# Two edits to a two-layer attention and mixture-of-experts kernel: the nesting of the overflow jobs' branches, and the row count of the first layer's down matmuls

## The chip, the cores and the metric

One core of one Trainium2 chip. The metric is the device time of one execution in microseconds (us), the median of several runs.

## The reference, cut to what matters

Input `x` is 256 tokens of 192 channels. Two layers run one after the other; each is attention and then a mixture of 8 experts, top 2 of 8 per token:

```python
x = x + L0_attention(ln(x))                       # 12 heads, relative positions
t = t + (ln(t) + sum_e w_e * (silu(n @ gate_e.T) * (n @ up_e.T)) @ down_e.T)   # n = ln(t)
x = x + L1_attention(ln(x))
t = t + sum_e w_e * (relu(n @ w1_e.T + b1_e) @ w2_e.T + b2_e)
```

The hidden sizes of the eight experts of layer 0 are 432, 528, 624, 752, 896, 1088, 1312 and 1584; those of layer 1 are all 768. Everything is float32.

## The kernel before, in words

**Slots.** Each expert gets 96 slots (`SLOTS`) for its tokens. The main pass of a layer computes all 8 experts at once: the 128 output partitions of TensorE are split into four quarters of 32 (`q` = 0 to 3, `QUADS`). Quarters 0 to 2 hold the three thirds of one "wide" expert's slots, quarter 3 holds a third of a "narrow" expert's. `WIDE[0]` is experts 1, 2, 3, 4, 5, 7 in this order; `NARROW[0]` is 0, 0, 0, 6, 6, 6 (each third in turn). An expert's hidden layer is cut into blocks of 128: `TILES0` is 4, 5, 5, 6, 7, 9, 11, 13. So each quarter walks a stream of 45 blocks, and a "macro" takes 4 columns of the stream (12 macros, the last with one column).

**One macro on TensorE** is, in this order: `first_upper` (L1398, gate and up products over channels 0 to 127, tiles of 128 rows by 32 columns), `turn_hidden` (L1426 in layer 0, L1435 in layer 1: transposes of the hidden values of the macro before, tile 128 by 128), `turn_weighted` (L1364) or `combine_main` (L1373), both 128 by 128, `first_lower` (L1413, the other 64 channels, tiles of 64 rows by 32 columns), `down_main` (L1453) of the macro before. `down_main` walks the columns; in each it issues four matmuls, one for each quarter, into the quarter's own 32 partitions of one PSUM bank. The contraction runs over the 128 rows of the block. Where the last block of an expert has fewer than 128 real hidden units, the weights below them are zeros that the host padded in, so all 128 rows count.

**Heights of tiles.**
**Jobs.** A token beyond slot 96 of its expert in layer 1 goes to a "job", an extra pass over one expert (L1329, L1331, L1333 and L1344 on TensorE, L919 and L933 on VectorE). VectorE counts the jobs at run time and stores the number (0 to `JOBS` = 5). SyncE, ScalarE, VectorE and TensorE each read it and branch in `jobs` (L405 to L426), which is called with `body(k)` = the k-th job and `otherwise(k)` = what ends the layer when there are k jobs. `otherwise(k)` is, for k > 0: on TensorE `combine_job(k - 1)` (L1352: four matmul instructions, after a wait for VectorE's L919); on VectorE two waits (`no_more`), behind which the output adds L1086 follow; on SyncE and ScalarE nothing. `tail` is VectorE's last macro, and nothing elsewhere.

The code of an If is laid out in memory in the order written: the body of the If, then the body of the Else. Branches to branches go straight to the last target. Float32 matmuls are two LDWEIGHTS and two MATMUL instructions each on TensorE. The whole second layer stands inside a further If (L1583), whose Else holds a second copy of it, so the end of TensorE's program is thousands of instructions behind the jobs that are run here.

Of the kernel before, what the change touches and what calls it, by code (L numbers as in the profile page):

```python
# [12 lines left out]
P = 128  # L13
# [10 lines left out]
C = 192  # L24
# [19 lines left out]
HID0 = [432, 528, 624, 752, 896, 1088, 1312, 1584]  # L44
# [9 lines left out]
UNIT = 32  # L54
# [27 lines left out]
def metaformer_kernel(nc, x_in, weights_hi, weights_lo, weights_mid, params, rel_in, const_in, experts0, experts1,  # L82
                      bias1_in, bias1_slots, bias2_in, out):
    with ExitStack() as ctx:
        def sb(name, shape, dtype=F32):
            return ctx.enter_context(nc.sbuf_tensor(name, [P] + shape, dtype))
# [5 lines left out]
        w0 = sb("w0", [OFF0[E]])  # L92
# [66 lines left out]
        hT = hT_room.rearrange("p (b s) -> p b s", b=TILES1)  # L159
# [123 lines left out]
        tiles_of = (TILES0, [TILES1] * E)  # L283
# [11 lines left out]
        def expert_of(layer, q, i):  # L295
            return (WIDE, NARROW)[part_of(q)][layer][i]
# [5 lines left out]
        def blocks_of(layer, q, m):  # L302

            return stream_of[layer][part_of(q)][MACRO[layer] * m:MACRO[layer] * (m + 1)]
# [27 lines left out]
        def y_bank_of(layer, i):  # L332
            return bank[5 + (i % 2 if layer == 0 else 0)]
# [71 lines left out]
        def jobs(eng, body, otherwise, tail=lambda: None):  # L405

            eng.wait_ge(jobs_ready, 1)
            number = eng.value_load(job_regs[0:1, 0:1], min_val=0, max_val=JOBS)

            def rest(k):  # L410
                if k == JOBS:
                    otherwise(k)
                    return
                with eng.If(number < k + 1):
                    otherwise(k)
                with eng.Else():
                    body(k)
                    rest(k + 1)

            with eng.If(number > 0):  # L420
                tail()
                body(0)
                rest(1)
            with eng.Else():
                tail()
                otherwise(0)  # L426

        def job_tokens(k):

# [31 lines left out]
        def _(sp):  # L461
# [22 lines left out]
            def load_job(k):  # L484
# [6 lines left out]
                sp.dma_start(w0[:, at:at + SIZE1], experts1[:, bass.ds(expert, 1), :].rearrange("p e c -> p (e c)")).then_inc(job_landed[k], 16)  # L491

            jobs(sp, load_job, lambda k: None)
            sp.wait_ge(x_ready, 4)
            sp.dma_start(out.rearrange("(t p) c -> p t c", p=P), x[:]).then_inc(out_landed, 16)
# [63 lines left out]
        def _(act):  # L559
# [73 lines left out]
            for layer in range(2):  # L633
# [59 lines left out]
                if layer == 1:  # L693
                    main_macros(1, range(MACROS[1]))
                    jobs(act, lambda k: stream(1, job_sems, steps_of(1, k)), lambda k: None)
                else:
                    main_macros(0, range(BEFORE_TAIL[0]))
                    most = largest_count(act)
                    with act.If(most > SLOTS):
                        main_macros(0, range(BEFORE_TAIL[0], MACROS[0]))  # L700
                        extra_passes(act, most, lambda i, e: stream(0, over[i], steps_of(0, e)),
                                     lambda i, e: [(over[i]["silu_ready"], len(steps_of(0, e)))])
                    with act.Else():
                        main_macros(0, range(BEFORE_TAIL[0], MACROS[0]))
                    load_table(ACT.Exp)

        @block.vector
        def _(dve):
# [308 lines left out]
            def experts(layer):  # L1017
# [25 lines left out]
                if layer == 0:  # L1043
                    most = largest_count(dve)
                    with dve.If(most > SLOTS):
                        tail()
                        dve.wait_ge(main[0]["combined"], GROUPS)
                        extra_passes(dve, most, extra, skipped)
                    with dve.Else():
                        tail()  # L1050
                        dve.wait_ge(main[0]["combined"], GROUPS)
                else:
                    def job(k):
                        if k == 0:
                            dve.wait_ge(main[1]["combined"], GROUPS - 1)
                        else:
                            pick_job(k)
                            copy_job(k)
                        stream(1, job_sems, steps_of(1, k))

                    def no_more(k):
                        if k > 0:
                            dve.wait_ge(job_sems["combined"], k)
                        dve.wait_ge(main[1]["combined"], GROUPS)

                    jobs(dve, job, no_more, tail)
# [22 lines left out]
        def _(pe):  # L1089
# [348 lines left out]
            def down_main(layer, m):  # L1438

                sems = main[layer]  # L1440
                pe.wait_ge(sems["hT_act"], m + 1)
                count = len(blocks_of(layer, 0, m))
                for col in range(count):
                    if layer == 1 and col == STEPS1:
                        pe.wait_ge(sems["hT_vec"], m + 1)
                    for q in range(QUADS):
                        i, b = blocks_of(layer, q, m)[col]
                        e = expert_of(layer, q, i)
                        again = i - 1 if layer == 0 else i
                        if b == 0 and q in (0, UNITS) and again > 0:  # L1450
                            pe.wait_ge(sems["wide_ready" if q == 0 else "narrow_ready"], again)
                        at = BEGIN[layer][e] + (3 * HID0[e] if layer == 0 else HID1 + HALF1) + b * C
                        last = nc.tensor.matmul(y_bank_of(layer, i)[UNIT * q:UNIT * (q + 1), 0:C], hT[:, col, UNIT * q:UNIT * (q + 1)],  # L1453
                                                w0[:, at:at + C], start=b == 0, stop=b + 1 == tiles_of[layer][e],
                                                tile_position=(0, UNIT * q), skip_group_check=True)
                last.then_inc(sems["down_done"], 1)

            def experts(layer):
# [12 lines left out]
                for m in range(MACROS[layer]):  # L1471
                    first_upper(layer, m)
                    if m > 0:
                        turn_hidden(layer, m - 1)
                    if m == 1:
                        pe.wait_ge(place_ready, layer + 1)
                        pe.wait_ge(counts_ready, layer + 1)
                    if 1 <= m <= 3:
                        turn_weighted(layer, m - 1)
                    if m == 4:  # L1480
                        pe.wait_ge(weightedT_ready, 3 * (layer + 1))
                        if layer == 1:
                            pe.wait_ge(combT_ready, 1)
                            pe.wait_ge(bias_landed, 48)
                            for t in range(TT):
                                nc.tensor.matmul(bank[4][:, t * C:(t + 1) * C], combT[0:E, t * P:(t + 1) * P], bias2[0:E, :],
                                                 start=t == 0, stop=False, skip_group_check=True)
                    for i in range(GROUPS):
                        if combined_at(layer, i) == m:
                            combine_main(layer, i)  # L1490
                    first_lower(layer, m)
                    if m > 0:
                        down_main(layer, m - 1)
                    if layer == 1 and m == MACROS[1] - 1:
                        gather_job(0)
                m = MACROS[layer]
                turn_hidden(layer, m - 1)
                for i in range(GROUPS):
                    if combined_at(layer, i) == m:
                        combine_main(layer, i)  # L1500
                down_main(layer, m - 1)
                if layer == 0:
                    combine_main(0, GROUPS - 1)
# [165 lines left out]
```

## Time and profile before

| what | us |
|---|---|
| median of 3 runs (215.47 to 217.16) | 217.03 |
| the profiled execution, its time | 217.16 |
| the profiled execution, its span, first to last instruction | 215.4 |
| TensorE busy | 199.9 |
| VectorE busy | 102.5 |
| ScalarE busy | 64.1 |
| GpSimd busy | 40.0 |

The span is what the views of the trace cover; 1.8 us of the time lie around it. PE is TensorE's matmuls, PEld its weight loads, DVE is VectorE, ACT ScalarE, POOL GpSimd, SP SyncE. A name with a q at its end (PEldq, DVEq) is an instruction that only the engine's sequencer handles, a branch for instance. L1453 is line 1453 of the kernel. A float32 matmul counts as two MATMUL rows.

### The profile page before, as it was taken

To read this page: it belongs to the slowest core of one execution; us is meant where nothing else is said; L and a number is where in the kernel's file an instruction comes from. 1 tells how busy PE (TensorE), PEld (TensorE's weight loads), DVE (VectorE), ACT (ScalarE), POOL (GpSimd) and SP (SyncE) were. 2 spreads that over 40 slices of the span, in tenths; PEclk is the share of its full clock that TensorE was granted. 3 is DMA by queue.
4 is the path that set the end of the run, shared out by engine and by line. 5 is a ranking of instruction groups with operands and counts; after the bars stand their busy time and mean duration, and the time that the engine had idled before them with its cause. 6 is when DMAs were issued, how large, how long until landed. Compare 5 with 4: busy or idle time off the path is not lost.

```text
span 215.4 us, 5413 instructions
## 1 busy us (share of the span) xinstructions
PE 199.9 (93%) x2291; PEld 139.2 (65%) x2291; DVE 102.5 (48%) x285; ACT 64.1 (30%) x146; POOL 40.0 (19%) x64
## 2 busy tenths in 40 slices
PE   7899999989899999999999789988898999999992
PEld 7789987657646546635545488755577455575881
DVE  0433387755933331121111422887559379755431
ACT  2232148734522222222222322678432100000010
POOL 1512030001798000000000010300015990000000
PEclk9999999999999999999999879999999999999999
DMA  6999999980400000000000099999300000320001
GB/s 207 374 427 443 429 418 441 449 361 4 170 3 3 3 0 3 0 3 3 0 8 3 10 356 448 414 421 426 125 0 3 3 3 0 111 114 0 3 0 41
DMA packets 4989, 33.55 MB, mean 156 GB/s; under 512 B 664, under 2 KB 2144, under 8 KB 2656
## 3 DMA queue, kind: packets, MB, share of 16 engines
q1 hardware_dynamic: 4384, 32.37, 36.9%
q10 hardware_dynamic: 576, 0.79, 1.2%
q8 instruction: 19, 0.31, 0.6%
q14 instruction: 10, 0.08, 0.1%
HBM read 32.95 MB, written 0.20 MB: 154 GB/s over the span
## 4 chain that ended last, share of the span: by engine, by line
PE 80%; DVE 7%; issue 5%; ACT 2%; DMA 2%; POOL 2%; DVEq 0%; POOLq 0%; ACTq 0%
PE bank L1453 13%; PE bank L1398 13%; PE bank L1413 7%; PE bank L1094 7%; PE bank L1201 5%; PE bank L1373 4%; PE bank L1162 4%; PE bank L1186 3%; PE bank L1426 3%; PE bank L1316 3%; PE bank L1213 3%; PE bank L1126 3%; PE bank L1435 2%; DMA x<-x_dram 2%; PE bank L1364 1%
## 5 line engine op out<-in xcount | busy, mean ns | idle before, releaser
L1094 PE MATMUL bank<-ones 128*128 128x128 f32 x196 | 29.6, 309 | 1.9 <-POOL ones L502 1.4
L1453 PE MATMUL bank<-w,scratch 128*32 128x192 f32 x648 | 30.1, 329 | 0.7 <-ACT scratch L590 0.7
L1398 PE MATMUL bank<-w,scratch 128*32 128x512 f32 (+3 forms) x332 | 30.6, 492 | 0.0
L1094 PEld LDWEIGHTS bank<-ones 128*128 128x128 f32 x196 | 27.4, 221 | 3.0 <-POOL ones L502 1.4
L1453 PEld LDWEIGHTS bank<-w,scratch 128*32 128x32 f32 x648 | 19.1, 109 | 15.4 <-issue 7.1
L891 DVE TENSOR_TENSOR scratch<-scratch,bank 128x512 f32<-128x512 f32 (+1 forms) x12 | 7.9, 655 | 37.1 <-ACT scratch L599 37.1
L666 ACT ACTIVATE scratch<-bank,neg_max 128x256 f32<-128x256 f32 x48 | 19.7, 480 | 14.1 <-DVE neg_max L785 13.9
L555 POOL TENSOR_SCALAR scratch<-const,place,gate 128x96 f32<-128x96 f32 x32 | 22.1, 706 | 0.5 <-issue 0.4
L510 POOL TENSOR_TENSOR rstd<-var_eps,minus_half 128x2 f32<-128x2 f32 x4 | 2.8, 710 | 103.9 <-DVE var_eps L736 103.9
L1398 PEld LDWEIGHTS bank<-w,scratch 128*32 128x32 f32 x332 | 11.2, 110 | 11.3 <-issue 8.9
L1413 PE MATMUL bank<-w,scratch 64*32 64x512 f32 (+3 forms) x332 | 17.8, 497 | 0.0
L785 DVE TENSOR_REDUCE neg_max<-bank 128x2 f32<-128x512 f32 x24 | 15.7, 683 | 3.1 <-PE bank L1186 3.1
L1201 PE MATMUL bank<-const,scratch 128*128 128x128 f32 x96 | 15.1, 284 | 2.0 <-ACT scratch L666 0.8
L590 ACT COPY scratch<-bank 128x512 f32<-128x512 f32 (+1 forms) x12 | 6.7, 560 | 32.9 <-PE bank L1426 32.9
L1201 PEld LDWEIGHTS bank<-const,scratch 128*128 128x128 f32 x96 | 10.1, 141 | 6.6 <-ACT scratch L666 4.9
L879 DVE COPY scratch<-bank 32x192 f32<-32x192 f32 (+1 forms) x24 | 8.6, 359 | 8.7 <-PE bank L1453 7.9
L791 DVE COPY scratch<-bank 128x512 f32<-128x512 f32 x16 | 11.0, 685 | 3.2 <-PE bank L1201 3.2
L592 ACT ACTIVATE scratch<-bank 128x384 f32<-128x384 f32 x6 | 2.9, 492 | 31.8 <-PE bank L1435 31.8
L599 ACT ACTIVATE scratch<-bank 128x512 f32<-128x512 f32 (+1 forms) x12 | 6.9, 571 | 13.0 <-PE bank L1413 13.0
L1373 PE MATMUL bank<-scratch 128*128 128x192 f32 x48 | 9.5, 332 | 1.0 <-DVE scratch L879 1.0
L1316 PE MATMUL bank<-parts 128*128 128x384 f32 (+1 forms) x40 | 8.3, 341 | 2.0 <-POOL parts L534 1.8
L1426 PEld LDWEIGHTS bank<-const,scratch 128*128 128x128 f32 x45 | 4.7, 141 | 7.2 <-issue 6.6
(177 smaller groups left out, 265.4 us busy)
## 6 DMA issues: line engine op xcount, KB each, us to landing
w<-experts_dram SPq DMA_DIRECT2D x9, 1152.0 KB, 16.9
w<-experts_dram SPq DMA_DIRECT2D x1, 3624.0 KB, 41.6
w<-experts_dram SPq DMA_DIRECT2D x1, 3024.0 KB, 23.8
w<-experts_dram SPq DMA_DIRECT2D x1, 2496.0 KB, 33.6
w<-bias_slots_dram SPq DMA_DIRECT2D x1, 2304.0 KB
w<-experts_dram SPq DMA_DIRECT2D x1, 2016.0 KB, 28.1
w<-experts_dram SPq DMA_DIRECT2D x1, 1704.0 KB, 17.1
w<-experts_dram SPq DMA_DIRECT2D x1, 1416.0 KB, 12.6
```

What stands on the lines that cost most here:

```text
L555: nc.gpsimd.tensor_scalar(to, of, place[:, t, e:e + 1], gate[:, t, e:e + 1], ALU.is_equal, ALU.mult).then_inc(weighted_ready, 1)
L666: nc.scalar.activation(probs[:, h % HB, t, :], bank[h % HB][:, t * TOK:(t + 1) * TOK], ACT.Exp, bias=neg_max[:, h, t:t + 1]).then_inc(prob ...
L785: nc.vector.tensor_reduce(neg_max[:, h, :], bank[h % HB][:].rearrange("p (t k) -> p t k", t=TT), AX_X, ALU.max, negate=True).then_inc(max_ ...
L791: nc.vector.tensor_copy(probsT[:, head % TRING], bank[4 + head % 2][:]).then_inc(probsT_vec, 1)
L1094: nc.tensor.matmul(bank[b][:, 0:P], ones[:], ones[:], start=True, stop=True)
L1201: last = nc.tensor.transpose(bank[4 + head % 2][:, at:at + P], probs[:, h % HB, t, k * P:(k + 1) * P], ident)
L1316: last = nc.tensor.matmul(out_ap, part[:, t, c * P:(c + 1) * P], tokens(t), start=i == 0 and t == 0, stop=i == 1 and t == TT - 1)
L1373: ins = nc.tensor.matmul(bank[4][:, t * C:(t + 1) * C], weightedT[:, i, t * P:(t + 1) * P], y_out[:, i % 3, :], start=layer == 0 and i == ...
L1398: nc.tensor.matmul(first_bank(m, which)[rows, to:to + wide], xe_hi[:, e, tokens_at(q, i)], w0[:, at:at + wide], start=col == 0, stop=False ...
L1413: last = nc.tensor.matmul(first_bank(m, which)[rows, to:to + wide], xe_lo[part, e, tokens_at(q, i)], w0[part, at:at + wide], start=False, ...
L1426: last = nc.tensor.transpose(bank[7][:, b * P:(b + 1) * P], gated[:, b * P:(b + 1) * P], ident)
L1453: last = nc.tensor.matmul(y_bank_of(layer, i)[UNIT * q:UNIT * (q + 1), 0:C], hT[:, col, UNIT * q:UNIT * (q + 1)], w0[:, at:at + C], start= ...
```

## The change

The recursion in `jobs` now begins at k = 0, and each level is an If on `number > k` whose body is the job and whose Else is `otherwise(k)`. Before, levels 1 to 4 were an If on `number < k + 1` with `otherwise(k)` in its body and the job in its Else. Level 0 is as it was. And `down_main` gives the matmuls of layer 0 only the real rows of each block.

```diff
+++ jobs
@@
                 if k == JOBS:
                     otherwise(k)
                     return
-                with eng.If(number < k + 1):
-                    otherwise(k)
-                with eng.Else():
+                with eng.If(number > k):
+                    if k == 0:
+                        tail()
                     body(k)
                     rest(k + 1)
-
-            with eng.If(number > 0):
-                tail()
-                body(0)
-                rest(1)
-            with eng.Else():
-                tail()
-                otherwise(0)
+                with eng.Else():
+                    if k == 0:
+                        tail()
+                    otherwise(k)
+
+            rest(0)
+++ down_main
@@
+                        k = min(P, HID0[e] - b * P) if layer == 0 else P
                         at = BEGIN[layer][e] + (3 * HID0[e] if layer == 0 else HID1 + HALF1) + b * C
-                        last = nc.tensor.matmul(y_bank_of(layer, i)[UNIT * q:UNIT * (q + 1), 0:C], hT[:, col, UNIT * q:UNIT * (q + 1)],
-                                                w0[:, at:at + C], start=b == 0, stop=b + 1 == tiles_of[layer][e],
+                        last = nc.tensor.matmul(y_bank_of(layer, i)[UNIT * q:UNIT * (q + 1), 0:C], hT[0:k, col, UNIT * q:UNIT * (q + 1)],
+                                                w0[0:k, at:at + C], start=b == 0, stop=b + 1 == tiles_of[layer][e],
                                                 tile_position=(0, UNIT * q), skip_group_check=True)
```

## Rows read from the trace of the kernel before

**Rows 1.** The page: busy time by engine, and slices of TensorE and its clock.
```profile
PE 199.9 (93%) x2291; PEld 139.2 (65%) x2291; DVE 102.5 (48%) x285; ACT 64.1 (30%) x146; POOL 40.0 (19%) x64
...
PE   7899999989899999999999789988898999999992
...
PEclk9999999999999999999999879999999999999999
```
**Rows 2.** The chain of waits from 60 to 125 us: start us, us, what.
```profile
82.67 1.02 PE bank L1413 x16
83.69 1.44 PE bank L1453 x32
...
86.91 0.59 PE bank L1426 x4
87.50 0.65 PE bank L1373 x4
...
92.95 1.02 PE bank L1413 x16
93.97 1.44 PE bank L1453 x32
95.41 1.72 PE bank L1398 x16
97.13 0.59 PE bank L1426 x4
```
**Rows 3.** The same chain in layer 1.
```profile
177.84 0.44 PE bank L1364 x4
178.27 0.81 PE bank L1413 x16
179.08 2.09 PE bank L1453 x48
181.16 1.29 PE bank L1398 x16
```
**Rows 4.** One source line each, L1373 and L1352: duration ns min/median/max.
```profile
L1373 PE MATMUL bank<-scratch x48: 326/326/430, 81.2 to 206.4; 128*128 128x192 f32 x48
L1352 PE MATMUL bank<-scratch,w x4: 326/326/430, 210.8 to 211.4; 96*128 96x192 f32 x4
```
**Rows 5.** The page's DMA issues: name, engine, count, KB each, us to landing.
```profile
w<-experts_dram SPq DMA_DIRECT2D x9, 1152.0 KB, 16.9
```
**Rows 6.** The source line L414 from 209 to 210 us, then from 211 to 212.
```profile
L414 PEldq COMPARE_BRANCH  x1: 68/68/68, 209.5 to 209.5; - x1
L414 PEldq COMPARE_BRANCH  x1: 3811/3811/3811, 210.8 to 210.8; - x1
L414 DVEq COMPARE_BRANCH  x1: 47/47/47, 211.8 to 211.8; - x1
```
**Rows 7.** The chain of waits at the end.
```profile
210.42 0.36 DVE scratch L919
210.79 0.04 issue
210.83 0.93 PE bank L1352 x4
211.76 0.03 issue
211.79 0.05 DVEq L414
211.84 0.50 issue
212.34 0.35 DVE x L1086
```
**Rows 8.** The timeline at the end, and the output's DMA issue on the page.
```profile
212.98 0.40 SPq L495 DMA_DIRECT2D out_dram<-x  x1
...
out_dram<-x SPq DMA_DIRECT2D x1, 192.0 KB, 2.0
```
**Rows 9.** DMA queues, whole span: instruction fetches; then 202.2 to 209.5 us in 40 slices.
```profile
q8 instruction: 19, 0.31, 0.6%
...
DMA  4000000000000000000000000000000000000000
...
q8 instruction: 1, 0.02, 1.1%
```
**Rows 10.** Busy time in a stretch: us, PE (x), PEld (x), DVE, ACT, POOL, clock, DMA.
```profile
202.29:209.50 7.21, 7.19 (x83) 5.89 (x81) 2.64 (x8) 0.61 (x3) 0.00 (x0) 1.00 0.00 0
```
**Rows 11.** The timeline around the end of layer 0.
```profile
121.08 0.89 PE L1373 MATMUL bank<-scratch 128*128 128x192 f32 x4 [0.96 <-DVE scratch L879]
122.22 0.62 DVE L1079 TENSOR_TENSOR x<-xn,bank 128x192 f32<-128x192 f32 x2 [1.29 <-PE bank L1373]
```
**Rows 12.** ScalarE: its branch of L699, and its timeline around it.
```profile
L699 ACTq COMPARE_BRANCH  x1: 60/60/60, 109.8 to 109.8; - x1
...
112.70 0.59 ACT L590 COPY scratch<-bank 128x512 f32<-128x512 f32 x1 [3.07 <-PE bank L1426]
```

## The prediction

> **What bounds the kernel now.** I read the page's busy times first: TensorE is busy for 93% of the span, at full clock in nearly every slice [rows 1]. Then the chain of waits. Through the experts of layer 0 every piece of it is TensorE, macro after macro, one piece starting where the last ends [rows 2]; layer 1 repeats that [rows 3]. So what `down_main` costs in layer 0 is paid in full, up to waits of about 1 us near 117 us. At the end the chain alternates: VectorE's L919, TensorE's combine L1352, a branch on VectorE, its adds L1086 [rows 7], the output's DMA [rows 8]. The ninth expert load shows that exactly one job was run besides the eight experts [rows 5]. So of the branches only the one after job 0 decides, and it says "no second job".
>
> **Edit 1, the rows of the down matmuls.** The last block has 48, 16, 112, 112, 128, 64, 32, 48 real rows for experts 0 to 7. Ends of blocks stand at columns 4 (16 rows), 9 (112), 15 (112), 22 (128), 31 (64), 44 (48) of the wide stream, three quarters each, and at 3, 7, 11 (48), 22, 33, 44 (32) of the narrow one, one quarter each. 112 rows keep the tile 128 high. That leaves 3 wide ends (9 matmuls) and 6 narrow ones: 15 shorter matmuls of 180, in eight columns (3, 4, 7, 11, 22, 31, 33, 44).
>
> Fewer rows save nothing: with 192 columns, an instruction of 96 rows takes 326 ns, one of 128 rows 326 ns [rows 4]. No instruction is added or removed. What changes is that in those eight columns the four matmuls no longer stand on tiles of one height.
>
> What is a change of tile shape worth? `down_main` with 32 instructions (four columns) takes 1.44 us [rows 2], with 48 (six columns) 2.09 [rows 3]: a column is (2.09 - 1.44) / 2 = 0.325, and 1.44 - 4 x 0.325 = 0.14 are left for going into it from L1413's 64-row tiles. L1398, which follows on tiles of the same 128*32 shape, takes 1.72 for 512-wide pieces and 1.29 for 384: the ratio is that of the widths, so nothing is left over. L1413 has 1.02 and 0.81: 0.21 for 128 columns, 0.84 for 512, left over 0.18. Four transposes take 0.59 when entered from another shape (L1426), 0.44 when not (L1364): 0.15. So a change of shape costs 0.14 to 0.18, one without a change nothing; I take 0.15.
>
> A column of four takes 0.325 because its quarters run side by side; two matmuls of 192 columns that cannot do so take 0.65 (L1373, four instructions [rows 2]), 0.325 each. If tiles of two heights don't run together, a mixed column takes 2 x 0.325 instead of 0.325. Changes of shape: columns 22 and 33 go away from the common height and back, 2 each; 3, 7, 11 and 31 end their macro, and L1398 follows at the common shape, 2 each as well; 4 and 44 are entered through a change that is there anyway, 1 each. In all 6 x 2 + 2 = 14. Sum: 8 x 0.325 + 14 x 0.15 = 2.6 + 2.1 = 4.7 us. With 0.18 a change it is 5.1. No row shows a mixed column, so the bounds are wide: nothing at the low end (a gain is excluded, as the columns streamed and the 326 ns stay), 5.1 at the high end. I take 4.7, because every neighbouring pair of shapes in [rows 2, 3] pays and only equal ones don't. Nothing hides it: TensorE has no idle time there that another engine ended.
>
> The Trainium skill, TensorEngine Tiling (Array Packing), section Key Properties, says that changing the tiling mode, unlike changing the tile, drains the TensorE. By that the whole engine empties between the heights, which gives the sum just made; the section also calls tiles independent, and if that held across heights only the shorter tile's own quarter would pause, the second rival.
>
> **Edit 2, the branches.** The instructions run are the same; their places are not. Before, the code for "one job only" stands right behind job 0: TensorE's compare takes 0.07 us at 209.5, the combine follows and only waits for L919. Then comes the jump to the end of the program, 3.81 us [rows 6], which nobody waits for: it ends at 214.64, under the adds, the output's issue at 212.98 and its 2.0 us [rows 8].
>
> Now the bodies of jobs 1 to 4 come first. One is 20 gather instructions, 9 x 4 + 6 x 4 for its products, 8 for the combine, 2 for the wait and the compare: 90. Four of them with the last combine and three Else parts of 9 are about 400 instructions, over which TensorE must jump before L1352. How far is that? The fetches brought 0.31 MB in 19 pieces, 16 KB each, for 2291 + 2291 instructions: about 250 a piece [rows 1, 9]. The last fetch before the end falls at the start of the stretch from 202.2; from there TensorE took 83 + 81 = 164 instructions and fetched nothing [rows 9, 10]. So the compare stands 160 to 250 into its piece, and 400 further is the piece after the next. Fetches so far came singly, one for each piece used, so I expect the next piece to be there and not that one. The price then is that of the one far jump in the trace: the combine starts at 209.50 + 3.81 = 213.31 instead of 210.83, 2.5 later; 1.33 of the 3.81 are hidden under what is left of job 0 and L919. Bounds: nothing, if the target is there already; ScalarE's jump over several hundred instructions at L699 was over within 112.70 - 109.8 = 2.9 us [rows 12], which would make 1.6 here. I keep 2.5, the row of the same engine. Queued behind the branch on TensorE are L1352 and the jump to the end; for L1352 wait VectorE's adds, SyncE's output DMA and so the end. The jump to the end now starts at 213.3 and ends at 217.2, still under the output, which moves by nearly as much.
>
> VectorE gains: its jump of about 90 instructions over the further jobs is now ahead of its wait, where it is idle. From L1352's end to the add are 0.58 us [rows 7], against 0.25 at the end of layer 0, where the branch only goes to the next block [rows 11]. A jump over some 20 instructions, level 0's Else, stays. The gain lies between 0 and 0.33; I take 0.2. ScalarE and SyncE branch under other work and have nothing behind it but the output's wait. The compare before job 0 is laid out as before.
>
> Sum: 4.7 + 2.5 - 0.2 = 7.0 us. Against the profiled execution's 217.16 that is 224.2; this execution lies 0.13 above the median of the runs, so 224.0. Own range: from 4.6 (0.14 a change) + 1.6 - 0.3 (217.0 + 5.9 = 222.9) to 5.1 + 2.5 (224.6), and 0.6 more for the scatter of the runs, 225.2.
>
> **The rivals.**
> 1. The jump's target is there already. For it: no row shows how far ahead TensorE's store reaches. Against it: one fetch per piece. Edit 2 is then -0.2: 217.0 + 4.7 - 0.2 = 221.5. The Trainium skill, Runtime: NRT & Kernel Launch, section Instruction fetch mechanics, gives TensorE room for 2048 instructions, by which this rival holds if the room is filled ahead, and in the same section says that a taken branch out of a window of two pages stalls, by which the forecast holds.
> 2. Quarters are independent across heights: only the 14 changes are paid, 2.1, and the jump stalls: 217.0 + 2.1 + 2.3 = 221.4. For it: the quarters of one height do overlap, and no row shows a single quarter changing. Against it: the price is nearly the same whichever shapes meet, as if the whole array emptied each time.
> 3. The heights make no difference at all, the jump stalls: 217.0 + 2.3 = 219.3. Against it: the 0.14 to 0.18 above.
> 4. Not slower. The place is the end: with matmuls of fewer rows free (326 ns either way) and the target fetched in time, only VectorE's shorter jump is left: 217.0 - 0.3 = 216.7. It decides as soon as the branch costs TensorE less than the 1.33 us up to L919's end and a mixed column costs nothing. For it: both edits run the same instructions. Against it: the shape changes and the 3.81 us.
>
> **How the numbers follow.** Forecast 0.62, rival 1 0.19, rival 2 0.10, rival 3 0.05, rival 4 0.04. The range goes from 220.4, below rivals 1 and 2, to 225.2, and leaves out rivals 3 and 4 and some scatter. 1% is 2.2 us, about what a measurement of this kernel can tell. Faster by more: 0.02, for something not thought of. Within 1%: rival 4 and a part of rival 3, 0.06. Slower: 0.92.
>
> **What would show it.** In the profile after: L1453 in layer 0 at 2.1 us (1.44 + 0.62) for macros with one mixed column, the one with columns 4 and 7 near 2.5; the start of layer 1's L1094 near 127 instead of 122.3; a branch of L414 on TensorE of 3 to 4 us before L1352, and L1352 about 2.5 us behind L919; one more instruction fetch ahead of it; the gap from L1352 to L1086 near 0.4. The prediction is wrong if L1453 in layer 0 stays at 1.44, or if L1352 follows L919 at once.

## The result: 3.3% slower, and the profile after

| | before | after |
|---|---|---|
| time, median | 216.33 us (4 runs, 215.47 to 217.16) | 222.82 us (4 runs, 222.47 to 224.26) |
| profiled execution, time / span | 217.16 / 215.4 us | 224.36 / 222.2 us |
| ratio after / before | | 1.033, 95% interval 1.028 to 1.039 |

The two profiled executions differ by 7.2 us, 6.8 of it in the span; the other 0.4 lie outside it, in the time that no row shows (2.2 us for 1.8). Up to `down_main` the line numbers of after are 2 lower than those of before (L1094 is L1092, L1352 is L1350), and L1453 is L1452.

The page first: the busy time and the slices of TensorE and its clock in the kernel after.

```profile
PE 203.7 (92%) x2291; PEld 139.0 (63%) x2291; DVE 102.6 (46%) x285; ACT 64.0 (29%) x146; POOL 39.8 (18%) x64
...
PE   7899999989899999999999789988898999999951
...
PEclk9999999999999999999999889999999999999996
...
q8 instruction: 21, 0.34, 0.7%
```

The same 2291 matmuls are busy for 3.8 us more than in [rows 1]; the last slices show a half-busy TensorE and then a lower clock, which the kernel before doesn't have. There are two instruction fetches more ("q8 instruction") than in [rows 9].

The chain of waits through the experts of layer 0, after (start us, us, what):

```profile
66.09 1.04 PE bank L1411 x24
67.12 1.89 PE bank L1452 x32
69.02 1.89 PE bank L1396 x24
...
72.97 2.02 PE bank L1452 x32
75.00 1.85 PE bank L1396 x16
...
91.06 1.44 PE bank L1452 x32
92.49 1.72 PE bank L1396 x16
...
95.81 2.01 PE bank L1452 x32
97.82 1.72 PE bank L1396 x16
...
123.14 0.97 PE bank L1452 x8
```

The same pieces of the kernel before:

```profile
66.08 1.04 PE bank L1413 x24
67.11 1.46 PE bank L1453 x32
68.58 1.77 PE bank L1398 x24
...
72.41 1.46 PE bank L1453 x32
73.87 1.72 PE bank L1398 x16
...
119.59 0.58 PE bank L1453 x8
...
122.27 5.24 PE bank L1094 x30
```

A macro with no cut below 112 rows is as it was (91.06, 1.44, followed by 1.72). One with a mixed column in its middle has the whole price in its own piece (95.81: 2.01 for 1.44, +0.57). One whose mixed column ends it has a part in the next piece, since the shape changes back there (67.12: 1.89 for 1.46 and 1.89 for 1.77, +0.55). The macro with columns 4 and 7 has 2.02 and 1.85 for 1.46 and 1.72: +0.69 for both columns together, of which 0.56 is what such an end costs elsewhere (0.55 to 0.56). So column 4 cost 0.13. The last piece, with column 44, has 0.97 for 0.58.

Layer 1's keep-clock starts at 126.19 instead of 122.27: **3.92 us for the rows**. And the end of the chain, after:

```profile
214.15 0.36 DVE scratch L917
214.52 2.61 issue
217.12 1.00 PE bank L1350 x4
...
218.36 0.35 DVE x L1084
```

TensorE's branches, the source lines L414 and L419 after, from 212 to 223 us:

```profile
L414 PEldq COMPARE_BRANCH  x1: 3839/3839/3839, 213.2 to 213.2; - x1
...
L419 PEldq COMPARE_BRANCH  x1: 4647/4647/4647, 217.1 to 217.1; - x1
```

Against [rows 7]: L917 starts 3.73 later (of the 3.92, L1092 gave back 0.26: 4.98 for 5.24, both partly at half clock, of which more below). Then there are 2.61 us of "issue" where 0.04 stood, the branch of L414: 2.57 more. The gap from the combine to the add is 0.23 instead of 0.58: 0.35 less. The combine takes 1.00 instead of 0.93, because the clock falls in it. Last, the timeline's output DMA and its time on the page, after:

```profile
219.00 0.39 SPq L493 DMA_DIRECT2D out_dram<-x  x1
...
out_dram<-x SPq DMA_DIRECT2D x1, 192.0 KB, 2.8
```

In [rows 8] the issue is at 212.98 and takes 2.0 us to land, and the span ends 2.4 after the issue; here it ends 3.2 after it: 0.8 more. The sum is 3.73 + 2.57 + 0.07 - 0.35 + 0.8 = 6.8.

The DMA of after from 218.0 to 222.2 us, in 40 slices, and its one instruction fetch there; then the one fetch of before from 211.0 to 215.4:

```profile
GB/s 0 0 0 0 0 0 156 0 0 0 0 0 0 0 0 0 0 0 161 307 307 315 300 278 103 15 7 7 15 22 29 7 0 0 0 0 0 0 0 0
...
q8 instruction: 1, 0.02, 2.6%
...
q8 instruction: 1, 0.02, 1.3%
```

The share is that of 16 engines over the stretch, so after's fetch took 0.026 x 16 x 4.2 = 1.7 us and before's 0.9. After's begins at 218.7 and so runs to 220.4, into the output's packets, which begin at 219.9, and the last of these come at 7 to 29 GB/s where the others have some 300.

### The profile page after: what moved, and what is told of

Its sections match the earlier page's. It is cut to its first block, busy times and chain, and to the rows that moved or that the text cites. A ratio compares the mean times of both kernels' runs of the same rounds, so it can differ in the third digit from the quotient of the medians.

```text
span 222.2 us, 5411 instructions
## 1 busy us (share of the span) xinstructions
PE 203.7 (92%) x2291; PEld 139.0 (63%) x2291; DVE 102.6 (46%) x285; ACT 64.0 (29%) x146; POOL 39.8 (18%) x64
## 4 chain that ended last, share of the span: by engine, by line
PE 79%; DVE 7%; issue 6%; ACT 2%; DMA 2%; POOL 2%; DVEq 0%; POOLq 0%; ACTq 0%
PE bank L1452 15%; PE bank L1396 13%; PE bank L1411 7%; PE bank L1092 7%; PE bank L1199 4%; PE bank L1371 4%; PE bank L1160 4%; PE bank L1184 3%; PE bank L1424 3%; PE bank L1314 3%; PE bank L1211 3%; PE bank L1124 3%; PE bank L1433 2%; DMA x<-x_dram 2%; PE bank L1362 1%
## 5 line engine op out<-in xcount | busy, mean ns | idle before, releaser
L1452 PE MATMUL bank<-w,scratch 128*32 128x192 f32 (+4 forms) x648 | 33.7, 329 | 0.7 <-ACT scratch L588 0.7
L1452 PEld LDWEIGHTS bank<-w,scratch 128*32 128x32 f32 (+4 forms) x648 | 19.5, 109 | 18.6 <-issue 10.5
L1092 PE MATMUL bank<-ones 128*128 128x128 f32 x196 | 29.1, 306 | 1.8 <-POOL ones L500 1.4
L1092 PEld LDWEIGHTS bank<-ones 128*128 128x128 f32 x196 | 27.0, 217 | 3.0 <-POOL ones L500 1.4
L1396 PEld LDWEIGHTS bank<-w,scratch 128*32 128x32 f32 x332 | 11.1, 109 | 11.9 <-issue 9.3
L1199 PEld LDWEIGHTS bank<-const,scratch 128*128 128x128 f32 x96 | 10.1, 141 | 6.6 <-ACT scratch L664 4.9
L1184 PE MATMUL bank<-parts 32*128 32x256 f32 x96 | 8.9, 302 | 0.4 <-POOL parts L528 0.4
```

The source lines that it names most:

```text
L1092: nc.tensor.matmul(bank[b][:, 0:P], ones[:], ones[:], start=True, stop=True)
L1184: last = nc.tensor.matmul(bank[b][:, t * TOK:(t + 1) * TOK], left[rows, g, t * P:(t + 1) * P], right[rows, g, :] if right is not None else ...
L1199: last = nc.tensor.transpose(bank[4 + head % 2][:, at:at + P], probs[:, h % HB, t, k * P:(k + 1) * P], ident)
L1396: nc.tensor.matmul(first_bank(m, which)[rows, to:to + wide], xe_hi[:, e, tokens_at(q, i)], w0[:, at:at + wide], start=col == 0, stop=False ...
```

## The experiments

Twelve kernels. Measured beside them, the kernel before had medians of 215.62, 215.54 and 215.54 us. Its runs stand in two groups: 55 of the 61 lie at 214.9 to 215.8 and six at 217.0 to 217.5, and the profiled execution shown ahead (217.16) is of the second kind. The windows of before and of e4 below show the difference to be a stretch at half clock in layer 1.

**e1, the nesting alone.** The new `jobs` in the kernel before:

```
-                with eng.If(number < k + 1):
-                    otherwise(k)
-                with eng.Else():
+                with eng.If(number > k):
...
                     body(k)
                     rest(k + 1)
+                with eng.Else():
...
+                    otherwise(k)
```

> The kernel before with the new nesting in jobs alone; down_main is as before. My theory (TensorE's jump to the code for one job only fetches its target, VectorE's shorter jump gives a little back, and the program's end comes later behind the adds): L1352 starts 2.5 to 2.6 us behind L919, the gap from L1352 to L1086 is 0.23, the stretch from the output's issue to the end is 3.2 instead of 2.4, so +3.0 us, about 219.3. Rival 1 (the stall belongs to the changed rows, whose shapes move the code or the time of the fetches): L1352 follows L919 at once and the time is 216.0. Rival 2 (the 0.8 us behind the adds came from the rows' edit or from the scatter of runs): +2.2, 218.5.

218.73 us, ratio 1.014 (1.010 to 1.018), so +3.1. The end of its chain of waits:

```profile
208.80 0.36 DVE scratch L917
209.16 2.41 issue
211.57 1.41 PE bank L1350 x4
```

The stall is there without the rows, so rival 1 falls. The combine took 1.41 for 0.93, and the granted clock from 211.5 to 214.0 was 0.57 (the lower level, 1.2 GHz, for most of it); TensorE had run nothing for 2.8 us ahead of it. From the output's issue (213.85) to the end of the span are 2.85 us, 0.45 more than in before. That lies between the theory's 3.2 and rival 2's 2.4, and the time of 218.73 is nearer to the rival's 218.5. But in e2 below, with the rows alone, the stretch is 2.4 (216.43 to 218.8), so the later end does belong to this edit, as 0.45 of it here. That it is 0.8 in after fits a fetch that begins closer to the output's issue there (218.7 and 219.00, here 212.6 and 213.85), but no run parts the two.

**e2, the rows alone.**

```
+                        k = min(P, HID0[e] - b * P) if layer == 0 else P
...
-                        last = nc.tensor.matmul(y_bank_of(layer, i)[UNIT * q:UNIT * (q + 1), 0:C], hT[:, col, UNIT * q:UNIT * (q + 1)],
+                        last = nc.tensor.matmul(y_bank_of(layer, i)[UNIT * q:UNIT * (q + 1), 0:C], hT[0:k, col, UNIT * q:UNIT * (q + 1)],
...
```

> The kernel before with the shorter last blocks in down_main alone; jobs is as before. My theory (tiles of two heights in a column don't run together, and every change of height costs 0.1 to 0.15 us): layer 1's keep-clock starts 3.9 us later than before and nothing of it is given back, L1352 follows L919 at once, and the end is as before: 216.3 + 3.9 = 220.2. Rival (the later start of layer 1 is partly given back at the joins that wait for VectorE or for the expert loads): under 219.0.

220.99 us, ratio 1.024 (1.020 to 1.029): +5.4, where both theories had 3.9 or less. The layer 0 pieces are those of after and L1352 follows L919 at once. What neither theory had stands in the windows behind 124 us (us; busy and count of PE, PEld, DVE, ACT, POOL; granted clock; DMA share; GB/s). In e2:

```profile
126.00:128.00 2.00, 2.00 (x11) 1.91 (x10) 1.31 (x6) 0.00 (x0) 0.00 (x0) 0.50 0.00 0
```

The clock falls to half for about 3 us. The profiled execution of before has that fall too, at 122.7 to 126.1:

```profile
124.00:126.00 2.00, 2.00 (x11) 2.00 (x11) 0.67 (x3) 0.88 (x2) 0.60 (x1) 0.50 0.74 272
```

and its L1094, 30 instructions, takes 5.24 us. The profile of e4 (below), of a run at 215.7, has a clock of 1.00 there and 3.61 for the same line. So the fall is worth some 1.6 us there: 5.24 - 3.61. In e2's own profile it costs less, as the combine L1373 is in it too (1.50 for 0.89) and L1094 takes 4.39: L1094 ends 1.15 us later than in e11 below, which has the same rows and no fall (130.83 for 129.68). In the kernel before it comes in six runs of 61, by their times; e2 has it in its profile, and its four runs all have a mean clock of 0.989 to 0.991 and lie at 220.7 to 221.2. The median is 1.5 us above 215.6 + 3.9.

**e3, the nesting on every engine but TensorE.**

```
+            if eng is not nc.tensor:
...
+            else:
...
```

> The kernel before with the new nesting on VectorE, ScalarE and SyncE, and the old one on TensorE. My theory (VectorE's jump over the further jobs moves ahead of its wait; only TensorE's jump costs): the gap from L1352 to L1086 is 0.23 instead of 0.58, and the end is 0.35 us earlier, 216.0, within the scatter of the before. Rival (part of the 3.2 us behind the output's issue comes from another engine's branch, SyncE's or ScalarE's): the end comes up to 0.8 us later than before in spite of the shorter gap, 216.8.

215.63 us, ratio 1.001 (0.998 to 1.003). The gap from the combine to the add fell from 0.58 to 0.23 (the combine ends at 211.82, L1103 starts at 212.06), and from the output's issue (212.70) to the end (215.1) are 2.4: the later end is TensorE's doing. The time doesn't show the 0.35 us: the seven runs without the stretch at half clock have spans of 213.3 to 213.6, where before mostly has 213.6 to 213.9, but 2.0 to 2.2 us outside the span for 1.7 to 1.9. Most runs of every kernel with the new nesting, be it on all engines or not on TensorE, have such a longer rest (up to 2.3 us, e8 apart), and what it is no row shows.

**e4, only the 112-row blocks cut.**

```
+                        k = k if k > 64 else P
```

> The kernel before with the rows cut only where the last block has 112 rows (columns 9 and 15, six matmuls); the blocks of 16 to 64 rows stay at 128. My theory (the row count costs nothing, the height of the tile does, and 112 rows keep it at 128): L1453 stays at 1.44 in every macro, no change, 216.3. Rival (any matmul with fewer rows than its neighbours breaks the stream): 0.3 to 0.55 us for each of the two columns, 216.9 to 217.4.

215.62 us, ratio 1.000 (0.998 to 1.002). All pieces of L1455, its down matmuls, are as before. A window of it, and its line in the chain, for the clock:

```profile
124.00:126.00 2.00, 2.00 (x20) 2.00 (x20) 0.68 (x3) 0.88 (x2) 0.62 (x1) 1.00 0.86 295
```
```profile
122.28 3.61 PE bank L1094 x30
```

The row count is free; what costs is the height of the tile.

**e5, the same heights changed, but for all four quarters of a column.** Rows from 32 on are left out of y in eight columns.

```
+                        k = 32 if layer == 0 and MACRO[0] * m + col in (3, 4, 7, 11, 22, 31, 33, 44) else P
```

> The kernel before with 32 rows for all four quarters in the eight columns 3, 4, 7, 11, 22, 31, 33 and 44 of layer 0's down matmuls: their rows from 32 on are left out of the sum for y. So the shape changes in the same places, but no column holds two heights. My theory (a change of height costs about 0.1 to 0.15 us, and a column of two heights a second pass of 0.33): 14 changes, 1.4 to 2.1 us, layer 1's keep-clock starts at 123.7 to 124.4, and a whole column's macro takes 1.5 to 1.75 instead of 1.84 to 2.02. Rival (the change of height is the whole price, 0.28 each way, and mixing costs nothing): 3.9 us as with the real rows, 126.2.

217.30 us, ratio 1.010 (1.007 to 1.013). Its chain:

```profile
65.95 1.04 PE bank L1413 x24
...
94.77 1.71 PE bank L1454 x32
...
121.21 0.57 PE bank L1454 x8
...
123.72 3.61 PE bank L1094 x30
```

From the first piece (0.13 earlier than in before) L1094 comes 1.58 us later; the pieces of the seven macros are together 1.70 longer, and the gap ahead of L1094 is shorter (0.14 for 0.29). A column in the middle, with a change on either side, costs 1.71 - 1.44 = 0.27, so 0.135 a change; column 44 costs nothing here (0.57 for 0.58). Held against this run, each of after's six macros with a mixed column is 0.30 longer, the one with columns 4 and 7 no more than the others, and column 44 is 0.40 longer: 2.2 in all. So the changes are 1.7 of the 3.9, and two heights in one column the other 2.2. The rival is out.

**e6, column 4 alone cut.**

```
+                        k = k if MACRO[0] * m + col == 4 else P
```

> The kernel before with the rows cut in column 4 alone (three quarters with 16 rows, the fourth with 128). With all eight columns cut, column 4 cost only 0.13 us, where a mixed column entered through a change should cost 0.325 + 0.15. My theory (the fourth quarter's stream only falls one column behind, its last column runs by itself, and in the full edit column 7's short block would have run by itself anyway, so the two shared one pass): alone, column 4 costs 0.4 to 0.48, layer 1's keep-clock starts at 122.7. Rival (column 4 is cheap by itself, as it is entered through a change): 0.13, start at 122.4.

215.95 us, ratio 1.003 (1.000 to 1.005). Its chain at that macro, and then the timeline of TensorE from 73.88 us:

```profile
72.50 1.73 PE bank L1455 x31
74.22 1.88 PE bank L1398 x14
...
122.75 3.61 PE bank L1094 x30
```
```profile
73.90 0.60 PE L1398 MATMUL bank<-w,scratch 128*32 128x512 f32 x3
74.06 0.33 PE L1455 MATMUL bank<-w,scratch 128*32 128x192 f32 x1
```

+0.27 and +0.16 against before, and L1094 comes 0.40 later, counted from the L1413 of two macros earlier (66.16). Alone, the column costs 0.40, three times what it cost beside column 7. The rival (cheap by itself) is out, and the size is the theory's. The timeline shows the fourth quarter a column behind: the other three start L1398 at 73.90, while its last two matmuls of L1455 run (the last at 74.06), and it starts L1398 at 74.22, 0.32 later. So the last column doesn't run by itself, as the theory had it, but beside the others' L1398; the lag is paid where all four must meet again, at L1426. And in after, the matmuls of L1452 with 16 and with 48 rows, columns 4 and 7:

```profile
L1452 PE MATMUL bank<-w,scratch x6: 321/333/345, 72.9 to 73.1; 16*32 16x192 f32 x6
...
L1452 PE MATMUL bank<-w,scratch x2: 322/334/347, 74.5 to 74.7; 48*32 48x192 f32 x2
```

Between them, from 73.4 to 74.2, start the 24 of 128 rows, four at a time: the fourth quarter's of columns 4, 5 and 6 beside the others' of columns 5, 6 and 7. So the lag that column 4 makes is taken up ahead of column 7's short block, and only the 0.13 of its change is left.

**e7, e8 and e9, how far the jump goes.** The new nesting, with TensorE's code for the last three, two or one of the further jobs left out (`k <= 1`, `k <= 2`, `k <= 3`); the data never run them.

```
-                    body(k)
+                    if k <= 1 or eng is not nc.tensor:
+                        body(k)
                     rest(k + 1)
```

> The new nesting in jobs alone, with TensorE's code for jobs 2, 3 and 4 left out; the data never run it, so nothing that is computed changes. TensorE's jump to the one-job code is then over about 120 instructions instead of 400. My theory (the jump stalls because its target lies beyond what has been fetched, two pieces of 16 KB on): L1352 follows L919 within 0.1 to 0.4 us, and the time is 216.0 to 216.5. Rival (a taken branch costs TensorE about 3.8 us at any distance): L1352 starts 2.4 to 2.6 us behind L919 as in the full new nesting, 218.7.

> The new nesting in jobs alone, with TensorE's code for jobs 3 and 4 left out; the data never run it. The jump is over about 210 instructions. My theory (it is the distance in pieces of about 250 instructions that decides): the target is at most one piece on, the piece that is there already, so again no stall, 216.0 to 216.5. Rival 1 (only the piece being run is there): L1352 starts 2.4 us behind L919, 218.7. Rival 2 (a part of the fetch is left, as it begins when the piece before is entered): 0.5 to 2 us behind, 217 to 218.

> The new nesting in jobs alone, with TensorE's code for job 4 left out; the data never run it. The jump is over about 305 instructions: with 210 there was no stall, with 400 there was. My theory (the target must lie in the piece being run or in the next one; the compare stands 160 to 250 into its piece of about 250, so 305 further is 465 to 555 from its start): at the border, so either no stall or the full 2.4 to 2.6 us, and nothing between. Rival (the stall grows with the distance, since more has to be fetched): 1 to 2 us between L919's line and the combine.

The branch of L414 on TensorE ahead of the combine, in e9 and in e1:

```profile
L414 PEldq COMPARE_BRANCH  x1: 357/357/357, 208.3 to 208.3; - x1
```
```profile
L414 PEldq COMPARE_BRANCH  x1: 3639/3639/3639, 207.9 to 207.9; - x1
```

In e7 and in e8 it is 357 ns as well. The combine follows the copy within 0.04 us in all three. So about 120, 210 and 305 instructions cost 0.36 us, which is hidden, and about 400 cost 3.64: a step between 305 and 400, no slope, and e9's rival is out. e7's rival, that any taken branch costs 3.8 us, is out as well. The Trainium skill, Runtime: NRT & Kernel Launch, section Instruction fetch mechanics, says that a taken branch stalls when its target is not in the current window of two pages, while giving TensorE room for 2048 instructions. The traces agree with the window (0.36 us at about 305 instructions, 3.64 at about 400), not with a room of 2048 filled ahead.

e7 ran 215.76 us, ratio 1.001 (0.998 to 1.003); e9 216.03, 1.002 (1.000 to 1.004). e8 ran 218.51, 1.013 (1.010 to 1.016), and that its span doesn't show: its runs lie 3.8 to 4.1 us above their spans (217.80 over 213.7), those of e7 2.0 to 2.3, those of before 1.7 to 1.9. It is time outside the profiled span, and what it is no row shows. Two of its four runs have the fall of the clock as well (mean clock 0.990 and 0.991).

**e10, no jump at TensorE's end.** The new nesting, and the outer branch on TensorE turned round:

```
-            with pe.If(most < SLOTS + 1):
+            with pe.If(most > SLOTS):
+                extra_passes(pe, most, extra, skipped)
                 second_layer()
             with pe.Else():
-                extra_passes(pe, most, extra, skipped)
                 second_layer()
```

> The full new nesting in jobs, and on TensorE the outer branch turned round: the code for experts that overflow comes first, and the second layer's code last, so TensorE has no long jump at its end (it has one ahead of the second layer instead, which costs up to 3.8 us there). My theory (with the new nesting the end waits for that jump, 4.65 us from the combine on, and its fetches slow the output's transfer): from the output's issue to the end of the span 2.4 us, as in the kernel before, and not 2.8 to 3.2. Rival (the output's transfer is slower for another reason, such as the lower clock at the end): 2.8 to 3.2 us still.

224.30 us, ratio 1.039 (1.035 to 1.043), as the long jump now stands ahead of layer 1, where nothing hides it, and the clock is at its lower level behind it (0.50 from 124 to 130 us):

```profile
L1581 PEldq COMPARE_BRANCH  x1: 4731/4731/4731, 122.1 to 122.1; - x1
```

What was asked is the end. TensorE's branch behind the combine is now 0.19 us long. The output is issued at 219.62, lands in 2.0 us by its DMA row, and the span ends at 222.0: 2.4 after the issue, as in before. In its windows the clock there is at its lower level, as in after:

```profile
219.40:222.00 2.60, 0.00 (x0) 0.00 (x0) 0.19 (x1) 0.00 (x0) 0.00 (x0) 0.52 0.23 76
...
out_dram<-x SPq DMA_DIRECT2D x1, 192.0 KB, 2.0
```

So the clock doesn't delay the end; the jump does. By which way is not parted: in after the jump ends at 217.1 + 4.65 = 221.8 and the output lands at 219.0 + 2.8 = 221.8, and in e1 both come at 216.3. The landings themselves are late (2.8 and 2.4), which the fetch among the output's packets explains, but a jump that ends later than the output would have landed could hold the end as well.

**e11, the rows, and no idle stretch ahead of layer 1.**

```
                 if layer == 0:
+                    keep_clock(3)
                     combine_main(0, GROUPS - 1)
```

> The shorter last blocks alone, with three keep-clock matmuls put between the last down matmuls of layer 0 and the combine that waits for VectorE, where TensorE stood idle for about 0.9 us; the granted clock fell to one half just behind that in all runs of the rows alone. My theory (the idle stretch is what lets the clock fall): no fall, layer 1's first keep-clock group takes 3.6 us instead of 4.4 to 5.2, and the time is 215.6 + 3.9 = 219.5 instead of 221.0. Rival (the fall has another cause): 221.0 in most runs.

219.45 us (six runs, 218.84 to 219.66), ratio 1.016 (1.014 to 1.019). Its chain:

```profile
123.15 0.96 PE bank L1454 x8
124.11 0.86 PE bank L1094 x6
...
125.05 0.89 PE bank L1373 x4
...
126.07 3.61 PE bank L1094 x30
```

The three matmuls fill the wait for VectorE's L879 (0.9 us), the combine starts when it did, and L1094 takes 3.61. No run shows the fall (mean clock 0.996 to 1.000): 1.5 us less than e2, for work whose result nobody reads. e2 and e11 were measured at different times and e2 was not repeated, so that its fall would have come again beside e11 is assumed.

**e12, the version that came out of this:** e3's nesting and e11's three matmuls, with the down matmuls of before.

> Down matmuls as in the kernel before, the old nesting on TensorE and the new one on the other engines, and the three keep-clock matmuls of the run above. My theory (no change of height, no jump, VectorE's gap 0.35 us shorter, no fall of the clock): 215.4, and no run at 217; against the median of the kernel before 0.1 to 0.4 us less. Rival (the keep-clock matmuls delay the combine and so layer 1, and the fall stays): 215.6 to 216.0 with some runs at 217.

215.36 us (12 runs, 214.56 to 215.58), ratio 0.998 (0.996 to 1.000), the same at 2%. No run is above 215.6, where before has two of 23 at 217.2 and 217.5; with a fall as rare as that, twelve runs without one would be no surprise, so it is e11 that shows what the three matmuls do. The gain in the median, 0.2 us, is at the edge of what the interval can tell; of the 0.35 us that the span loses, a part comes back outside it, as in e3.

## Why the prediction was right, and where its terms were off

The forecast, 224.0 with slower at 0.92, held in sign, in its two large mechanisms and nearly in size: 222.82 lies in the range, between the forecast and the 221.5 and 221.4 of rivals 1 and 2, and the profile has what either leaves out, the stall of the one and the second passes of the other. Against the profiled execution, from which it was worked out (224.2), the profiled run after is 224.36, and that it is so near is luck: the 0.8 us too much for the mixed columns stand against 0.8 us at the output that the sum didn't have. Point by point:

- **Mixed columns serialise, every change of height costs.** Right in kind: e5 parts the two, 1.7 us for changes and 2.2 for mixing. The term was too big, 4.7 for a measured 3.92. A change is 0.135 and not 0.15, and the one into column 44 costs nothing. And "8 x 0.325" was one too many: beside column 7, column 4 costs its change alone. Of the other seven, six cost 0.30 each beyond their changes, and column 44 cost 0.40. The step took each column as closed, while the quarters run on by themselves and may be one column apart. The section Key Properties of the Trainium skill's TensorEngine Tiling (Array Packing) has both halves, that a change of mode drains and that tiles are independent. The traces agree with both: quarters of one height drift apart (0.32 us in e6), and none runs beside another height (in after, column 4's six matmuls of 16 rows start from 72.9 to 73.1, and the fourth quarter's of 128 rows only at 73.4, with those of column 5).
- **Fewer rows save nothing.** Right (e4, and 0.33 a pass in every mixed column).
- **The jump's target is not there, +2.5.** Right: 2.57, by a branch of 3.84 us against the 3.81 of the far jump. That the two are so close is in part luck, as the same branch took 3.64 in e1 and 3.31 in e10, and the far jump 3.27 in e4. e7 to e9 show that it is the distance. They also show it nearer than the working could say: with one job's body less it would have been free.
- **VectorE gains 0.2.** 0.35, just over its own upper bound of 0.33; the jump over level 0's Else was not worth the 0.13 left for it.
- **The jump to the end stays under the output.** This step failed. It was timed by itself, 3.81 us from 213.3, and the fetches of the jump were left out of the sum. It took 4.65 us and its last fetch ran into the output's packets, which landed in 2.8 instead of 2.0: +0.8 in after, +0.45 in e1 (2.85 for 2.4). So jump and landing end together, at 221.8. e10 takes the jump away, and the landing is 2.0 again.
- **The clock.** The forecast had no term for it, and took the profiled execution as the kernel. That execution had the 1.6 us fall in layer 1, which is rare in before, and the profile of after has it too; so it cancelled between the two profiles. Between medians it doesn't. By the terms, 215.6 + 3.9 + 3.1 = 222.6 without the fall and 224.1 with it; the ten runs of after are four at 222.3 to 223.0 (mean clock 0.989 to 0.992) and six at 223.8 to 224.7 (0.982 to 0.984). Only one of them has a profile, so that the four lack this fall is inferred from the mean clock.

L1453's own pieces came at 1.84 to 2.02 instead of the forecast 2.1 and 2.5, since a part of the price stands in the next line. The keep-clock of layer 1 came at 126.2 for 127.

What stays open: why the fall comes in four of four runs of e2 and, by their mean clock, in six of ten of after, but in six of 61 of before, with an idle stretch of 0.9 us in all three; whether it is the late packets or the late end of the jump that holds the end; and what e8, and to a lesser degree the other kernels with the new nesting, spend outside its span.

## What to carry to other kernels

Cutting operands to their real rows is no saving on TensorE where the columns streamed stay, and it costs as soon as neighbours end up on tiles of another height: pad to the common height. Where a branch chooses between a short and a long piece of code, put the piece that the data usually take right behind the compare, or within reach of it (here up to 305 instructions), and count what a jump fetches as well as how long it lasts. And before a profile is used as the baseline, hold its time and its clock against the other runs: a stretch at half clock can be 1.5 us that the kernel usually doesn't spend.

## What the runs showed of the hardware that was not expected

- TensorE's branch is a step: 0.36 us at about 120, 210 and 305 instructions, 3.3 to 3.8 us at about 400, and 3.3 to 4.7 us over the whole overflow code, to the end of the program or to the second layer.
- A DMA of 192 KB landed in 2.0 us where no fetch of TensorE's jump ran into it, and in 2.1 (e7, e9), 2.2 (e8), 2.4 (e1) and 2.8 (after) with the new nesting's later jump; in after the fetch took 1.7 us instead of 0.9.
- Three matmuls in an idle stretch of 0.9 us went with a clock that stayed up in 18 of 18 runs (e11, e12), where four of four (e2) and six of 61 (before) had lost 1.2 to 1.6 us just behind it.
- A change of tile height cost TensorE 0.135 us, and a column of two heights 0.30 to 0.40 more, unless the same quarter had a short block again before the next meeting of all four.
